# An adaLN block with attention and eight experts on one core: row maxima 14 steps ahead instead of 18, shift rows made in mid-round, first stacks in pieces, V bias folded, expert weights loaded early

**Trace summary.** One profiled execution on the slowest core, in us unless ns is written; L12 is line 12 of the kernel. 1 busy time (PEld: TensorE's weight loads), 2 busy tenths in 40 slices (PEclk: granted clock), 3 DMA queues, 4 the chain that ended last, 5 costly groups with the idle time before them and its releaser, 6 DMA issues.

```text
span 522.4 us, 10538 instructions
## 1 busy us (share of the span) xinstructions
PE 461.1 (88%) x3828; PEld 207.3 (40%) x3828; DVE 402.9 (77%) x606; ACT 357.6 (68%) x547; POOL 86.0 (16%) x208
## 2 busy tenths in 40 slices
PE   2879999999989999999999989998998287999996
PEld 2435522222222222222222222222242276789886
DVE  5646557998989899898988989899866047967867
ACT  2531167878888888888878888788778114758783
POOL 5104425500100010001000100010011301112310
PEclk9875558999999999999999999999999686989999
DMA  5130110112022021121220211211000100101002
GB/s 137 14 46 2 20 13 4 21 19 34 15 29 33 10 34 22 21 34 17 26 31 12 34 25 17 34 22 22 6 5 5 34 1 1 25 6 26 20 15 80
DMA packets 19200, 12.70 MB, mean 24 GB/s; under 512 B 7113, under 2 KB 15954, under 8 KB 19154
## 3 DMA queue, kind: packets, MB, share of 16 engines
q1 hardware_dynamic: 18866, 11.51, 14.6%
q10 hardware_dynamic: 288, 0.59, 0.4%
HBM read 3.37 MB, written 1.05 MB: 8 GB/s over the span
## 4 chain that ended last, share of the span: by engine, by line
PE 46%; DVE 38%; issue 6%; ACT 5%; SPq 3%; DMA 2%; POOL 0%; DVEq 0%; ACTq 0%; POOLq 0%
DVE tile_max L618 33%; PE ps L921 12%; PE ps L1012 9%; PE ps L907 6%; PE ps L889 6%; PE ps L1023 4%; ACT probs L536 3%; PE ps L856 2%; PE ps L854 2%; PE ps L998 1%; DMA x_sb<-in_L_attn_qkv_dram 1%; DVE neg_max L625 1%; SPq L253 1%; PE ps L960 1%; PE ps L1084 1%
## 5 line engine op out<-in xcount | busy, mean ns | idle before, releaser
L618 DVE TENSOR_REDUCE tile_max<-ps 128x2 f32<-128x1024 f32 x256 | 298.2, 1216 | 57.0 <-PE ps L889 56.9
L536 ACT ACTIVATE probs<-ps 128x1024 f32<-128x1024 f32 x341 | 265.6, 808 | 62.9 <-issue 30.1
L907 PE MATMUL ps<-QS,KS 51*128 51x512 bf16 x512 | 140.8, 391 | 10.2 <-ACT probs L536 6.2
L921 PE MATMUL ps<-probs,VS 128*9 128x256 f32 x2048 | 145.5, 387 | 0.4 <-ACT probs L536 0.3
L889 PE MATMUL ps<-KS,QS 48*128 48x512 bf16 x512 | 120.8, 403 | 16.8 <-DVE tile_max L618 10.4
L907 PEld LDWEIGHTS ps<-QS,KS 51*128 51x128 bf16 x512 | 36.7, 94 | 112.4 <-ACT probs L536 56.7
L921 PEld LDWEIGHTS ps<-probs,VS 128*9 128x9 f32 x2048 | 39.4, 90 | 69.5 <-issue 36.4
L364 POOL TENSOR_TENSOR max_parts<-neg_max,zeros 128x8 bf16<-128x8 f32 x32 | 6.5, 202 | 306.6 <-DVE neg_max L625 306.6
L889 PEld LDWEIGHTS ps<-KS,QS 48*128 48x128 bf16 x512 | 26.9, 94 | 64.3 <-DVE tile_max L618 53.3
L1012 PE MATMUL ps<-x_parts,w_parts 128*128 128x512 f32 x96 | 28.1, 446 | 10.1 <-POOL w_parts L426 9.9
L559 ACT ACTIVATE h2T<-ps,b2s 128x512 f32<-128x512 f32 x32 | 21.9, 690 | 17.4 <-PE ps L1012 17.4
(11 more groups left out here) (117 smaller groups left out, 301.4 us busy)
## 6 DMA issues: line engine op xcount, KB each, us to landing
attnT<-o_sb SPq DMA_DIRECT2D x128, 8.0 KB
KS<-k_parts SPq DMA_DIRECT2D x32, 48.0 KB
QS<-q_parts SPq DMA_DIRECT2D x32, 48.0 KB
x_sb<-in_L_attn_qkv_dram SPq DMA_DIRECT2D x4, 256.0 KB, 5.3
KS<-k_parts SPq DMA_DIRECT2D x32, 32.0 KB
QS<-q_parts SPq DMA_DIRECT2D x32, 32.0 KB
QS<-max_rows SPq DMA_DIRECT2D x64, 3.0 KB
sums<-o_sb SPq DMA_DIRECT2D x64, 2.0 KB
```

The lines of the kernel that those rows point to most:

```text
L536: nc.scalar.activation(probs[:, first % NH:first % NH + wide, :], ps[:, bank:bank + wide, :], ACT.Exp, scale=SCALE).then_inc(probs_rdy, wide)
L618: nc.vector.tensor_reduce(tile_max[:, (i // KT) % 4, i % KT, :], ps[:, bank:bank + 2, :], AX.X, ALU.max).then_inc(tile_done, 1)
L907: mm(ps[:, ST0 + h % 3, :], KS[r:r + ROWS, slot, kt * P:(kt + 1) * P], QS[r:r + ROWS, slot, half * HALF:(half + 1) * HALF], start=True, st ...
L921: ins = mm(ps[c * 32:c * 32 + D + 1, AV, 0:QW], VS[:, 2 * n + a, kt, 0:D + 1], probs[:, (2 * i + a) % NH, q * QW:(q + 1) * QW], start=(kt ...
```

**Timings so far.**

- time, median of 3 runs: 525.0 us (522.19 to 526.1)
- the profiled execution: time, span: 524.49 us, 522.4 us
- PE, DVE, ACT, POOL busy: 461.1, 402.9, 357.6, 86.0 us
- DVE maxima of 128 x 1024 (L618), 256 of them: 298.2 us, 1216 ns each
- ACT exponentials (L536), 341 of them: 265.6 us
- chain that ended last, by engine: PE 46%, DVE 38%, issue 6%, ACT 5%, SP queue 3%, DMA 2%
- granted PE clock, 40 to 64 us: 0.50
- granted PE clock, 92 to 400 us: 1.00
- DVE's last maximum ends: 381.4 us
- last copy of an attention output: 404.3 to 404.7 us

**Task.**

```python
mod = (_silu(L0_c) @ L0_wmod).reshape(2, 6, 1, -1)
sa, ca, ga, sb, cb, gb = (mod[:, i] for i in range(6))
ga, gb = (sign(g) * maximum(abs(g), 0.25) for g in (ga, gb))
h = layernorm(x) * (1 + ca) + sa
q, k, v = split(h @ w_in + b_in)                  # 16 heads of 8
attn = softmax(q k^T / sqrt(8))                   # per batch and head, 1024 x 1024
x = x + ga * ((attn v) @ w_out + b_out)
h = layernorm(x) * (1 + cb) + sb
probs = softmax(h @ gate_w.T + gate_b)
cw = einsum(onehot(top_k(probs, 2)), probs[..., :2])
out = sum_e cw[e] * (relu(relu(h @ w1[e] + b1[e]) @ w2[e] + b2[e]) @ w3[e] + b3[e])
x = x + gb * out
```

**Modification.**

- `AHEAD` is 14 instead of 18.
- The maxima of round u + 1 are transposed and copied in the middle of round u (after its fourth `attend`), no longer those of round u + 2 at its end. `shift_rows(u + 1)` stands ahead of `head_rows(u)`; the next pair's stack is issued in two halves, one after the odd round, one in the middle of the even round. Row scores take the first half of the keys for four query tiles and then the second half.
- The first pair's stack is moved in pieces, half from SyncE's queue and half from GpSimd's, as its parts are ready; the second batch's projections and the V projections are spread between the first 14 row scores.
- V's bias is no longer added by a matmul with a row of ones, sixteen times; instead b_v w_out is computed once and added to the output bias.
- The raw weights of experts 0 and 1 are loaded ahead of the rounds and split on GpSimd in rounds 8 and 9; the biases of all experts are loaded at once. The expert loops are unrolled.

```diff
-    AHEAD = 18
+    AHEAD = 14
@@ turns()
-                    ended = nxt % KT == KT - 1
+                    ended = nxt % GT == GT - 1
@@ SyncE
+        def first_block(eng, a, g, part, wide, at, queries, keys):
+            r, tok, head = a * GROUP + at * D, cols(g), slice(a * D, (a + 1) * D)
+            rows = slice(r, r + wide * D)
+            if queries:
+                eng.wait_ge((q_hi, mid_rdy, q_rdy)[wide - 1], (g + 1, 2 * g + 1, g + 1)[wide - 1])
+                eng.dma_start(QS[rows, 0, tok], q_parts[head, 0:wide, tok]).then_inc(queries[a], 16)
+            if keys:
+                eng.wait_ge((k_hi, mid_rdy, k_rdy)[part], (g + 1, 2 * g + 2, g + 1)[part])
+                eng.dma_start(KS[rows, 0, tok], k_parts[head, part:part + 1, tok].to_broadcast([D, wide, W])
+                              ).then_inc(keys[a], 16)
...
-            sp.wait_ge(k_rdy, GB)
-            sp.wait_ge(q_rdy, GB)
-            stack_pair(0)
+            first_pair(sp, 0)
             stack_pair(1)
             shift_rows(0)
             stack_pair(2)
-            shift_rows(1)
+            for e in range(2):
+                raw_weights(e, e)
+                raw_last(e, e)
...
             for u in range(ROUNDS):
-                if u + 2 < ROUNDS:
-                    shift_rows(u + 2)
+                if u + 1 < ROUNDS:
+                    shift_rows(u + 1)
+                n = u // 2 + 2
+                if u % 2 == 0 and u and n < PAIRS:
+                    stack_pair(n, (1,))
                 head_rows(u)
                 n = (u + 1) // 2 + 2
                 if u % 2 == 1 and n < PAIRS:
...
-                    stack_pair(n)
+                    stack_pair(n, (0,))
@@ GpSimd
+            first_pair(pool, 1)
...
+                if 8 <= u < 10:
+                    expert(u - 8, u - 8)
@@ ScalarE
-            def window(u):
-                if u + 2 < ROUNDS:
-                    rows_of_max(u + 2)
-                output(u)
+            def window(i):
+                u = i // KT
+                if i % KT == KT - 1:
+                    output(u)
+                elif u + 1 < ROUNDS:
+                    rows_of_max(u + 1)
@@ PE
-                mm(ps[:, GATE, t * P:(t + 1) * P], hT[:, tile * P:(tile + 1) * P], w_in_sb[:, 2 * E:3 * E],
-                   start=True, stop=False)
-                ins = mm(ps[:, GATE, t * P:(t + 1) * P], ones_row[:, :], bv_row[:, :], start=False, stop=True)
+                ins = mm(ps[:, GATE, t * P:(t + 1) * P], hT[:, tile * P:(tile + 1) * P], w_in_sb[:, 2 * E:3 * E],
+                         start=True, stop=True)
...
+        mm(ps[:, ST0 + 1, 0:P], bqk[:, 2:3].to_broadcast([P, P]), w_out_sb[:, :],
+           start=True, stop=True).then_inc(bvo_mm, 1)
...
-                (n, half, slot), qt, keys = parts_of(i // KT), i % KT // 2, i % 2
+                (n, half, slot), qt, keys = parts_of(i // KT), i % GT, i % KT // GT
...
-                if kt == 0:
+                if kt == GT:
                     pe.wait_ge(rows_rdy, min(u + 2, ROUNDS))
...
-                if kt == KT - 1 and u + 2 < ROUNDS:
-                    max_transpose(u + 2)
+                if kt == GT - 1 and u + 1 < ROUNDS:
+                    max_transpose(u + 1)
```

More of the change, by code:

```diff
@@ L62, in adaln_block @@
         gate_b_bc = sb("gate_b_bc", [P, NX])
-        b1s = sb("b1s", [P, 2])
-        b2s = sb("b2s", [P, 2])
+        b1T = sb("b1T", [P, NX])
+        b2T = sb("b2T", [P, NX])
         b3_sb = sb("b3_sb", [NX, O])
@@ L147, in adaln_block @@
         stack_in = [sem(f"stack_in{s}") for s in range(SLOTS)]
+        first_in, first_keys, first_queries = ([sem(f"{s}{a}") for a in range(2)]
+                                               for s in ("first_in", "first_keys", "first_queries"))
+        bvo_mm, bvo_rdy, b12_in = sem("bvo_mm"), sem("bvo_rdy"), sem("b12_in")
         shift_in = [sem(f"shift_in{s}") for s in range(4)]
@@ L180, in hid_count @@
         def hid_count(e, layer, g):
-            if isinstance(e, int) and e < 2:
+            if e < 2:
                 return FIRST.index((e, layer, g)) + 1
@@ L192, in expert_loop, with qk_bank @@
         def expert_loop(eng, body):
-            with eng.Fori(1, NX // 2) as i:
-                for s in range(2):
-                    body(2 * i + s, s)
+            for e in range(2, NX):
+                body(e, e % 2)
+        def qk_bank(g, j):
+            return QK0 + 2 * min(g, 1) + j
         CLUSTERS = STEPS * 2 // 3 + 1
@@ L218, in adaln_block, with stacks_landed, first_pair @@
         TAIL = next(k for k in range(CLUSTERS) if ahead_of(k) >= STEPS)
+        def stacks_landed(n):
+            return 16 * 12 * (n // SLOTS + (1 if n % SLOTS else 0))
+        def first_block(eng, a, g, part, wide, at, queries, keys):
[8 more added lines that the diff above has]
+                              ).then_inc(keys[a], 16)
+        def first_pair(eng, a):
+            eng.wait_ge(stacks_set, 1)
+            first_block(eng, a, 0, 2, 1, 5, first_in, None)
+            first_block(eng, a, 0, 0, 3, 0, None, first_in)
+            first_block(eng, a, 0, 1, 2, 3, first_in, first_in)
+            first_block(eng, a, 0, 0, 3, 0, first_in, None)
+            first_block(eng, a, 0, 2, 1, 5, None, first_in)
+            first_block(eng, a, 1, 0, 3, 0, None, first_keys)
+            first_block(eng, a, 1, 1, 2, 3, None, first_keys)
+            first_block(eng, a, 1, 2, 1, 5, None, first_keys)
+            for part, wide, at in ((2, 1, 5), (1, 2, 3), (0, 3, 0)):
+                first_block(eng, a, 1, part, wide, at, first_queries, None)
         def parts_of(u):
@@ L277, in head_rows, with raw_weights, raw_last @@
                                      o_sb[c * 32:c * 32 + D, u % 2, :]).then_inc(attn_in[g], 16)
-            sp.wait_ge(stacks_set, 1)
-            sp.wait_ge(k_rdy, GB)
-            sp.wait_ge(q_rdy, GB)
-            stack_pair(0)
+            def raw_weights(e, slot):
+                for layer, src in enumerate((w1, w2)):
+                    sp.dma_start(w12[:, slot, layer, :], src[bass.ds(e, 1), :, :].rearrange("o d n -> (o d) n")
+                                 ).then_inc(w_slot[slot], 16)
+            def raw_last(e, slot):
+                sp.dma_start(w3s[:, slot, :], w3[bass.ds(e, 1), :, :].rearrange("o d n -> (o d) n")
+                             ).then_inc(w3_slot[slot], 16)
+            first_pair(sp, 0)
             stack_pair(1)
@@ L296, in _, with next_weights @@
                         sp.wait_ge(k_rdy, G)
-                    stack_pair(n)
[L300 to L317, removed]
+                    stack_pair(n, (0,))
+            def next_weights(e, slot):
+                sp.wait_ge(w_split, e - 1)
+                raw_weights(e, slot)
+                sp.wait_ge(w3_rdy, e - 1)
+                raw_last(e, slot)
+            expert_loop(sp, next_weights)
             for g in range(G):
@@ L400, in residual_input, with split_weights, scale_last, expert @@
                                             ga_bout[:, b:b + 1, :].to_broadcast([P, KT, E]), ALU.add).then_inc(xg_rdy, 1)
+            def split_weights(e, slot):
+                pool.wait_ge(w_slot[slot], 16 * 2 * ((e - slot) // 2 + 1))
+                if e >= 2:
+                    pool.wait_ge(hid_mm, hid_count(e - 2, 1, G - 1))
+                whole = w12[:, slot, :, :].rearrange("p l n -> p (l n)")
+                hi, lo = (w12_parts[:, slot, part, :, :].rearrange("p l n -> p (l n)") for part in range(2))
+                nc.gpsimd.tensor_tensor(hi, whole, zeros[:, 0:1].to_broadcast([P, 2 * O]), ALU.add).then_inc(w_hi, 1)
+                pool.wait_ge(w_hi, e + 1)
+                nc.gpsimd.tensor_tensor(lo, whole, hi.bitcast(f32), ALU.subtract).then_inc(w_split, 1)
+            def scale_last(e, slot):
+                pool.wait_ge(w3_slot[slot], 16 * ((e - slot) // 2 + 1))
+                if e >= 2:
+                    pool.wait_ge(exp_mm, (e - 1) * G)
+                nc.gpsimd.tensor_tensor(w3g[:, slot, :, :], w3s[:, slot:slot + 1, :].to_broadcast([P, B, O]),
+                                        gates[:, 1, :, :], ALU.mult).then_inc(w3_rdy, 1)
+            def expert(e, slot):
+                split_weights(e, slot)
+                scale_last(e, slot)
             for u in range(ROUNDS):
@@ L415, in _ @@
                         late_parts(GB + u - 2, j)
-            for g in range(GB):
-                rstd_of(g, G)
[L419 to L445, removed]
+                if u == 6:
+                    nc.gpsimd.tensor_tensor(b3g[:, :, :], b3_sb[:, None, :].to_broadcast([NX, B, O]),
+                                            gates[0:NX, 1, :, :], ALU.mult).then_inc(b3_rdy, 1)
+                if 8 <= u < 10:
+                    expert(u - 8, u - 8)
+            for g in range(G):
+                rstd_of(g, G)
             expert_loop(pool, expert)
@@ L491, in _ @@
                 modulate(g, 0, g % 2, 0, 1)
-            act.wait_ge(bias_in, 32)
```

(145 more changed lines are left out.)

23 lines of the change are left out of this document (10 added, 13 removed).

**After the run.** Run time went up by 18.4%.

| | before | after |
|---|---|---|
| time, median | 525.6 us | 621.0 us |
| ratio, 95% interval | | 1.184 (1.176 to 1.191) |
| span of the profiled execution | 522.4 us | 618.6 us |
| first key score of the first round | 65.1 us | 42.9 us |
| last copy of an attention output begins | 404.3 us | 509.7 us |

The ahead-of-loop part is 22.2 us shorter, the part behind attention 9.2 us shorter, and the loop 127.6 us longer; together +96.2 us, the difference of the spans.

What follows compares the result with a forecast made beforehand. The vector engine's maxima were taken as busiest, 10.4 us a round, with SyncE's queue nearly as full. Sum: 525 + 63 (late shift rows) - 16 (ahead of the loop) - 9 (expert weights) = 563 us, range 530 to 592.

Steps and rivals of the forecast that it cites:

- a loss of 63 us net by late shift rows: Attention loop: late shift rows lose 73 us over 14 pairs of rounds, less perhaps 10 from less crowded copies: +63.
- a wait in each round: Attention loop: shift rows near 11.8 us against 8.2 after odd rounds, 12.0 against 10.4 in others; 3.6 + 1.6 us lost.
- 1.3 us a step and 10.4 us a round: Attention loop: the vector engine's maxima are busiest, at 1.3 us a step and 10.4 us a round of eight.
- 16 us ahead of the loop: Ahead of the loop: earlier pieces save about 6 us, four fewer steps and no V bias matmuls about 10.
- 9 us by early expert weights: Expert part: early weights remove the 9.9 us wait, of which 9 is counted.
- The strongest way to the other side: Attention loop: outputs copied earlier, shift rows land in time, only gains stand, 498 us; faster by over 1% given 0.17.

**Why the prediction was wrong.**

The direction was right, the size was not: forecast were 563 us with 530 to 592, measured 621.0.

**The main cause** is that shift rows (a round's row maxima, moved by two DMAs to where the key scores subtract them) are made in mid-round for the very next round, and so arrive after PE's in-order stream has come to the first key score that needs them. With that part undone (maxima transposed at the round's end, two rounds ahead, stacks issued whole, and 18 steps of lead) the kernel took 496.6 us instead of 621.0, and its loop 339.4 us, against 339.2 in the kernel before.

**The wait, with its queue, was placed and sized about right.** The forecast was a loss of 63 us net by late shift rows; the trace has 57.8 us of idle PE that they end. After the output of every second round, SyncE's queue has to issue the output's rows and half of the next pair's stack before it comes to the shift rows: 8.4 us in the wait looked at (forecast 8.3), and PE stood for 4.3 us (forecast 3.6). The forecast had a wait in each round, 3.6 and 1.6 us in turn, 15.6 us in six rounds; the trace has 4.4, 0, 4.3, 2.4, 1.4 and 0, which is 12.5. Taking all later stacks out of the queue brought the kernel from 621.0 to 550.7 us, so queueing is 70 of the 124 us; issuing the shift rows from GpSimd, which is busy for 15% of the time, with all the stacks still moved, gave nearly the same, 561.3 us. The other 54 us remain when the shift rows find the queue empty: copy, issue and landing take 2.7 us, and in about every third round PE has nothing left to do meanwhile and stands for 2.4 us. Both shares hold a part of the clock with them, and some 12 us of the 54 are not explained by waits or longer matmuls.

**The step that failed: the half clock behind the waits was left out of the sum.** The prediction carried over 1.3 us a step and 10.4 us a round for all that isn't waiting. But behind such a wait PE mostly went on at 1.2 instead of 2.4 GHz: after the one of 4.3 us a key score took 0.61 instead of 0.39 us, sixteen value matmuls 1.90 instead of 1.05. From 100 us on PE waits 18 times for shift rows, and 15 of the waits, of 1.4 to 4.4 us, end in a key score of 0.60 or 0.61 us. The granted clock was 0.84 and 0.77 in two stretches of 40 us where it had been 1.00. PE's matmuls of the loop rose from 407.1 to 473.5 us, by 66.4. This and the 57.8 us of waiting make 124.2 of the loop's 127.6 us.

That is bookkeeping, close but no proof, as a faster PE would also have come sooner to the key score that waits. The test was to keep PE busy during the waits with matmuls that compute nothing of use: the clock came back to 0.98 to 1.00, the kernel's own matmuls to 408.1 us, and the time fell from 621.0 to 602.0 us in spite of 77.4 us of added matmuls, more than the wait had room for. So at least 19 us come from the clock, about 50 by an estimate that takes off what the filling cost beyond the wait (77.4 - 46.1 us); no run has the full clock without that price. The kernel before showed such a fall: behind attention, PE has no instruction for 5 us, and the clock is 0.75 in these and 0.50 in the next five.

```profile
405.00:410.00 5.00, 0.00 (x0) 0.00 (x0) 0.00 (x0) 0.00 (x0) 0.00 (x0) 0.75 0.04 9
410.00:415.00 5.00, 0.89 (x2) 0.83 (x3) 0.00 (x0) 0.00 (x0) 2.11 (x4) 0.50 0.32 79
```

The Trainium skill describes this pattern in "TensorE: Matmul & The Clock Gate", section "HAM oscillation — how this bites in real kernels": a matmul loop that waits some microseconds for a DMA in every pass is throttled again in every pass. The trace agrees for the long waits: all eight of 4.2 to 4.4 us in the changed kernel were followed by matmuls at half clock. So were three of the five of 2.4 us; behind the other two the first key score took 0.39 us, and the clock fell within the next 4 us (mean 0.71 and 0.59).

**The gains were of the right kind and partly too small.** Forecast were 16 us ahead of the loop; the first key score moved from 65.1 to 42.9 us, 22.2 us. Forecast were 9 us by early expert weights; the part behind attention shrank by 9.2 us, and the 9.9 us wait for split weights is gone.

**The shorter lead** has no part in the loss: with 18 steps and the maxima still made in mid-round it took 617.8 us.

**The strongest way to the other side** was that the shift rows land in time because outputs are copied early enough, and that only the gains stand, with 498 us; by the prediction's own terms that is 525 - 16 - 9 = 500. The changed kernel didn't go that way. The figure is that of another kernel: the one in which shift rows are in time because they are made two rounds ahead again took 496.6 us.

**The queue's share** shows only when the queue is relieved without a new cost. Issued from ScalarE, shift rows stood behind no other DMA, but the two issues kept ScalarE from computing for 1.63 us in the round looked at, key scores waited 47.1 instead of 8.3 us for exponentials, and the kernel still took 593.2 us.

**What to carry to other kernels.**

When a transfer is made later, write down what its queue holds at that moment, in the order of the program, and compare the sum with what the in-order engine has left to do until it needs the data; an average load of 95% says nothing of the one transfer that stands at its end. If PE stands for microseconds in a round, cost the matmuls behind each wait at the durations that the same trace shows at half clock, too. And test parts of a change alone: here one part of it lost 124 us, and the others gained 30 together.

**What the runs showed of the hardware.**

- Two small SBUF to SBUF DMAs (3 KB each) took 1.56 us to issue from SyncE's queue, 1.49 from ScalarE's, where they stop computation, and 1.10 from GpSimd's; from the issue of the second to its landing it was 1.83 us. The Trainium skill puts the fixed cost of a DMA issued from GpSimd at about 2.0 us ("DMA: Bandwidth & Descriptors", section "Anatomy of one DMA — SWDGE (gpsimd) path"). The traces agree roughly: from issue to landing, the changed kernel lists 1.8 to 2.1 us for transfers of 8 to 24 KB from GpSimd's queue, and with the shift rows issued from there their 3 KB took 1.7 us.
- A pause of PE as short as 2.08 us was already followed by a key score at half clock (0.60 us), with the shift rows issued from GpSimd; one of 3.11 us in the same run was followed by one of 0.41 us. With the later stacks left out, PE paused nine times for 2.4 us between 100 and 410 us. In the 4 us behind six of these pauses the clock was 0.50 to 0.69, behind three it stayed at 1.00. So one trace can show both for the same pause, and a loss by the clock can't be read from the length of a single wait.
- From 40 to 64 us of the kernel before, PE is listed as busy for 23.68 of 24 us, with 73 matmuls, and the clock was 0.50 all the same. That a profile lists PE as busy is no sign of the full clock.
- Matmuls whose result nobody reads can pay: 330 of them, busy for 77.4 us, brought the clock back to 0.98 to 1.00 and the kernel from 621.0 to 602.0 us. They are no substitute for the data in time.
